# Both selective scans of a hybrid block as one unrolled stream, with a channel-major convolution in 512-token blocks and decays from broadcast running sums

## Chip, cores, metric

One Trainium2 chip, one core. The metric is the device time of one execution in microseconds (us), median over runs; lower is better. All data are float32.

## What is computed

The input has 8 sequences of 64 x 16 = 1024 tokens with 128 channels. An attention layer and a feed-forward layer come first and are not touched by the change, and a mixture of experts comes last. Between them stand two selective scans, one forward and one backward in time, on the layer-normalised tokens `u`; their outputs are added to the residual. Each scan is, cut to what matters:

```python
zxbcdt = u @ in_proj                       # 128 -> 256 (z) + 384 (x, B, C) + 4 (dt)
conv = sum(xp[:, i:i + l, :] * conv_w[:, i] for i in range(4)) + conv_b
xbc = silu(conv);  xh, Bm, Cm = split(xbc, [256, 320])
dt = softplus(dt + dt_bias);  A = -exp(A_log);  dA = dt * A
# per chunk: Acs = cumsum(dA); 4 heads of 64 channels, state of 64 x 256
Y_diag = einsum(C, B, exp(Acs[l] - Acs[s]) for s <= l, x * dt)
Y_off  = (C @ state) * exp(Acs)
state  = state * exp(Acs[last]) + B^T @ (x * dt * exp(Acs[last] - Acs))
y = Y_diag + Y_off + xh * D
yg = y * silu(z)
out = (yg * rsqrt(mean(yg ** 2) + eps) * norm_w) @ out_proj
```

The kernel uses chunks of 128 tokens (`P`), which computes the same function.

## The kernel before

`hybrid` runs the stages one after the other: `setup`, `attention`, `feed_forward`, `scan` for side 0 (forward), `scan` for side 1 (backward), `route`, `experts`. Each stage is a block with one instruction stream for each engine, written out by hand; semaphores order the engines, and the block ends with a barrier. Every engine works through its stream strictly in order, so a wait holds up all that stands behind it on that engine.

`feed_forward` writes the transposed tokens `u_t` (channels on partitions) group by group to HBM (L642), at its end the zeros at both edges of each sequence (L644, L645), and the raw step sizes to `k["dt"]`, which stays on chip.

`scan` handles 64 items (8 sequences x 8 tiles of 128 tokens), the sequences innermost, in a software pipeline of depth 3 with four items written out for each turn of the loop (`two_by_two`). At step n, stage 0 works on item n, stage 1 on item n-1, stage 2 on n-2 and stage 3 on n-3. By stage:

- Stage 0: SyncE loads the item's tokens with a halo of 3 on both sides (L952). TensorE computes the convolution as 3 channel blocks x 4 taps of matmuls with tap-scaled weights, accumulating in `ps_c` (L1019), and z in `ps_z` (L1023). ScalarE takes tanh of both (L1070, L1075), VectorE makes silu of them (L1179 to L1198). GpSimd writes `spread`, the mask times the item's `da` for each head (L1096).
- Stage 1: TensorE transposes x and B to token-major (`ps_n`), makes the product of B and C (`ps_g`, L1007) and, by a matmul of a triangle with `spread`, the sums of the decay exponents (`ps_l`, L1011). ScalarE exponentiates them (L1064). VectorE masks the product (L1161) and scales x three ways, by dt, by the remaining decay and by D (L1167). GpSimd multiplies decay and product into `weight` (L1121).
- Stage 2: TensorE multiplies weights and x (L985), C and state (L987) and B and x (L990). VectorE scales, adds and updates the state (L1148, L1151, L1155). GpSimd fades the state (L1091), adds the D term (L1109) and gates (L1114).
- Stage 3: TensorE transposes the gated y, ScalarE copies it (L1053) and squares it (L1058), GpSimd makes the reciprocal root (L1103, L1105), TensorE multiplies with `w_out` (L995), and VectorE adds the scaled result to the residual (L1174).

Within one step TensorE's order is stage 3 (transposes), stage 2, stage 3 (output), stage 1, stage 0. A float32 matmul is executed as two MATMUL instructions, a transpose as one. Each scan has its own set-up: seven weight loads, softplus of dt, tap-scaled weights, running sums, exponentials.

Of the kernel before, what the change touches and what calls it, by code (L numbers as in the profile page):

```python
# [5 lines left out]
F32 = mybir.dt.float32  # L6
ALU = mybir.AluOpType
# [3 lines left out]
P = 128  # L11
# [553 lines left out]
def feed_forward(nc, d, k):  # L565
# [14 lines left out]
    with ExitStack() as ctx:  # L580
# [14 lines left out]
        zero, pause = sb("f_zero", [P, B, HALO]), sb("f_pause", [P, 1])  # L595
# [13 lines left out]
        u_stored, edges_stored = [sem("f_u_stored0"), sem("f_u_stored1")], sem("f_edges_stored")  # L609
# [13 lines left out]
        def _(sp):  # L623
# [21 lines left out]
            sp.dma_start(d["u_t"][:, :, HALO + T:], zero[:]).then_inc(edges_stored, 16)  # L645
            sp.wait_ge(edges_stored, 32)
# [93 lines left out]
        def _(pool):  # L740
# [3 lines left out]
            pool.memset(zero[:], 0.0).then_inc(constants, 1)  # L744
            pool.wait_ge(w_loaded, 16 * WLOADS)
            pool.wait_ge(constants, 4)
# [39 lines left out]
        def _(dve):  # L786
            dve.wait_ge(w_loaded, 16 * WLOADS)
            dve.wait_ge(constants, 4)
# [68 lines left out]
def scan(nc, d, k, side):  # L857

    fwd = side == 0
    name = "L1_attn_" + DIRS[side] + "_"
    inc, exc = (k["le"], k["gt"]) if fwd else (k["ge"], k["lt"])
    pre = f"m{side}_"
    HP = HEADS * HEAD  # L870
    S = 4
    with ExitStack() as ctx:
        sb = lambda n, shape: ctx.enter_context(nc.sbuf_tensor(pre + n, shape, F32))
        sem = semaphores(nc, ctx, pre)
        ps = lambda n, shape: ctx.enter_context(nc.psum_tensor(pre + n, shape, F32))
        in_proj, conv_w = sb("in_proj", [P, IN_PROJ]), sb("conv_w", [P, CONV, TAPS])
        w_conv, rows = sb("w_conv", [P, TAPS, CONV]), sb("rows", [5, P])
        cols, half_b = sb("cols", [P, 5]), sb("half_b", [P, 3])
        w_out_in, w_out = sb("w_out_in", [P, 2, C]), sb("w_out", [P, 2, C])
        a_log, a_pos, skip = sb("a_log", [P, HEADS]), sb("a_pos", [P, HEADS]), sb("skip", [P, HEADS])  # L880
        ones, power, eps = sb("ones", [P, P]), sb("power", [P, 1]), sb("eps", [P, 1])
        size, soft = sb("size", [P, ALL, HEADS]), sb("soft", [P, ALL, HEADS])
        dt, da = sb("dt", [P, ALL * HEADS]), sb("da", [P, ALL * HEADS])
        since, until = sb("since", [P, ALL * HEADS]), sb("until", [P, ALL * HEADS])
        whole = sb("whole", [D_STATE, ALL * HEADS])
        u_t = sb("u_t", [P, 2, P + 2 * HALO])
        gate_c, gate_z = sb("gate_c", [P, 3, P]), sb("gate_z", [P, D_INNER])
        x_t = sb("x_t", [P, 2, 2, P])
        b_t, c_t = sb("b_t", [D_STATE, 2, P]), sb("c_t", [D_STATE, S, P])
        silu_z = sb("silu_z", [P, S, D_INNER])  # L890
        spread, decay = sb("spread", [P, 2, HEADS, P]), sb("decay", [P, 2, HEADS, P])
        bc, weight = sb("bc", [P, 2, P]), sb("weight", [P, 2, HEADS, P])
        b_n = sb("b_n", [P, 2, D_STATE])
        x_dt, x_until, x_skip = sb("x_dt", [P, 2, HP]), sb("x_until", [P, 2, HP]), sb("x_skip", [P, 2, HP])
        state, faded = sb("state", [D_STATE, B * HP]), sb("faded", [D_STATE, 2, HP])
        y0, y1, y2, y3 = sb("y0", [P, 2, HP]), sb("y1", [P, 2, HP]), sb("y2", [P, 2, HP]), sb("y3", [P, 2, HP])
        square, mean, rstd = sb("square", [P, HP]), sb("mean", [P, 2]), sb("rstd", [P, 2])
        y_t = sb("y_t", [P, 2, P])
        ps_c, ps_z = ps("ps_c", [P, 3, P]), ps("ps_z", [P, 512])
        ps_n, ps_g, ps_l = ps("ps_n", [P, 512]), ps("ps_g", [P, 512]), ps("ps_l", [P, HEADS, P])  # L900
        ps_y, ps_s, ps_o = ps("ps_y", [P, 2, HP]), ps("ps_s", [P, 512]), ps("ps_o", [P, 512])
        w_loaded, const, rows_turned, rows_copied, taps_made = sem("w_loaded"), sem("const"), sem("rows_turned"), sem("rows_copied"), sem("taps_made")
        soft_step, dt_made, da_made, sums_made, sums_exp, steps_made = (sem("soft_step"), sem("dt_made"), sem("da_made"), sem("sums_made"),
                                                                         sem("sums_exp"), sem("steps_made"))
        u_loaded = [sem("u_loaded0"), sem("u_loaded1")]
        conv_made, z_made, conv_tanh, z_tanh = sem("conv_made"), sem("z_made"), sem("conv_tanh"), sem("z_tanh")
        conv_gate, z_gate, conv_done, z_done = sem("conv_gate"), sem("z_gate"), sem("conv_done"), sem("z_done")
# [10 lines left out]
        def where(n):  # L918

            return n % B, n // B if fwd else TILES - 1 - n // B  # L920
# [710 lines left out]
```

## Time and profile before

| | us |
|---|---|
| median of 3 runs | 4394.26 (4388.66 to 4401.52) |
| profiled execution, span | 4397.5 |
| from the last instruction of `feed_forward` to the last of the second scan | 1061 |
| one item of a scan, in the steady part | 7.77 |
| granted TensorE clock in the steady part of the scans | 1.00 of full speed |

No time outside the span of the profiled execution is given with it; the span is 3.2 us above the median of the runs, and that one of them lies at 4401.52 shows the spread. Of the span the attention has about 2820 us, the feed-forward 260, the scans 1061, the routing and the experts 232. In the page's strip of 40 slices the scans are the slices 29 to 38.

### The profile page before, as it was taken

The page shows a single profiled execution, that of the slowest core. Times are in us where ns is not written, and L with a number is a line of the kernel's source. Part 1 is how long each engine was busy: PE and PEld are TensorE (multiplying, and loading weights), DVE is VectorE, ACT ScalarE, POOL GpSimd, SP SyncE. Part 2 cuts the span into 40 slices and gives each one's busy share as a digit, 9 for nine tenths or more (in the row PEclk, how much of TensorE's full clock was granted, in tenths as well). Part 3 has the DMA queues.
Part 4 walks back from the last instruction along what each step waited for, and adds up shares of the span by engine and source line. Part 5 has one row for each costly group of instructions (what it writes and reads, how often), then busy time and mean ns, then how long its engine had stood idle before and what let it go on. Part 6 is the DMA issues. An engine that isn't in the chain of part 4 may idle for free. (4 is left out here: it accounts for less than half of the span.)

```text
span 4397.5 us, 86315 instructions
## 1 busy us (share of the span) xinstructions
PE 4033.9 (92%) x24558; PEld 3034.5 (69%) x24558; DVE 3614.4 (82%) x6785; ACT 3081.6 (70%) x10918; POOL 3043.8 (69%) x2120
## 2 busy tenths in 40 slices
PE   6999999999999999999999999778699998999977
PEld 3776767777777777777777777645577776777645
DVE  3999999999999999999999999767466665666641
ACT  4999999999999999999999999723233332333231
POOL 1788888788878887888887888666466665666610
PEclk7999999999999999999999999988799998999968
DMA  3000000000000000000000000010000000000117
GB/s 117 20 20 14 20 14 20 14 20 14 20 20 14 20 14 20 14 20 15 19 20 14 20 14 20 15 32 29 28 9 9 9 8 20 9 9 9 35 65 257
DMA packets 94560, 118.52 MB, mean 27 GB/s; under 512 B 12034, under 2 KB 64336, under 8 KB 94352
## 3 DMA queue, kind: packets, MB, share of 16 engines
q1 hardware_dynamic: 91024, 112.13, 8.2%
q10 hardware_dynamic: 3328, 4.46, 0.3%
q14 instruction: 181, 1.48, 0.1%
q8 instruction: 27, 0.44, 0.0%
HBM read 90.84 MB, written 12.87 MB: 24 GB/s over the span
## 5 line engine op out<-in xcount | busy, mean ns | idle before, releaser
L428 POOL TENSOR_TENSOR a_s<-a_s,a_col_inv 128x1024 f32<-128x1024 f32 x512 | 1213.2, 2369 | 534.8 <-DVE a_col_inv L478 534.7
L311 PEld LDWEIGHTS a_ps_z<-a_v,a_a_t 128*128 128x128 f32 x8192 | 990.3, 193 | 415.9 <-issue 209.2
L377 ACT ACTIVATE a_s<-a_ps_s,a_minus_top 128x64 f32<-128x64 f32 x4096 | 1173.1, 420 | 134.2 <-DVE a_minus_top L459 112.8
L311 PE MATMUL a_ps_z<-a_v,a_a_t 128*128 128x128 f32 x8192 | 1014.7, 277 | 134.7 <-DVE acc L499 131.3
L423 POOL TENSOR_TENSOR a_s<-a_s,a_row_inv 128x1024 f32<-128x1024 f32 x512 | 1021.8, 1996 | 75.4 <-DVE a_row_inv L490 75.4
L472 DVE TENSOR_REDUCE a_col_sum<-a_s 128x64 f32<-128x1024 f32 x512 | 1000.0, 1953 | 2.5 <-ACT a_s L388 2.4
L325 PE MATMUL a_ps_s<-a_k_t,a_q_t 128*128 128x512 f32 x2048 | 969.8, 596 | 0.7 <-ACT a_v L359 0.7
L377 ACT ACTIVATION_READ_ACCUMULATOR a_s<-a_ps_s,a_minus_top 128x1 f32 x3072 | 823.8, 321 | 0.0
L459 DVE TENSOR_REDUCE a_minus_top<-a_ps_s 128x8 f32<-128x512 f32 x1024 | 687.0, 671 | 27.4 <-PE a_ps_s L325 27.4
L325 PEld LDWEIGHTS a_ps_s<-a_k_t,a_q_t 128*128 128x128 f32 x2048 | 373.2, 192 | 373.4 <-issue 365.8
L366 ACT ACTIVATE a_a_t<-a_ps_t 128x512 f32<-128x512 f32 x1024 | 611.8, 708 | 16.4 <-PE a_ps_t L37 15.8
L388 ACT ACTIVATE a_s<-a_s 128x1024 f32<-128x1024 f32 x512 | 603.4, 1179 | 4.4 <-POOL a_s L423 4.4
L37 PE MATMUL a_ps_t<-ident,a_s 128*128 128x128 f32 x4096 | 540.5, 276 | 0.0
L37 PEld LDWEIGHTS a_ps_t<-ident,a_s 128*128 128x128 f32 x4096 | 473.3, 143 | 0.9 <-POOL a_s L428 0.9
L1019 PEld LDWEIGHTS m_ps_c<-m_u_t,m_w_conv 128*128 128x128 f32 x3072 | 367.9, 194 | 65.3 <-issue 65.3
L482 DVE TENSOR_REDUCE a_row_sum<-a_s 128x10 f32<-128x640 f32 x512 | 390.7, 763 | 0.0
L383 ACT ACTIVATE a_s<-a_s 128x512 f32<-128x512 f32 x512 | 377.7, 738 | 0.1
L1064 ACT ACTIVATE m_decay<-m_ps_l 128x512 f32<-128x512 f32 x128 | 76.5, 598 | 421.2 <-PE m_ps_l L1011 421.2
L1019 PE MATMUL m_ps_c<-m_u_t,m_w_conv 128*128 128x128 f32 x3072 | 368.4, 277 | 2.3 <-DVE m_until L1141 2.3
L466 DVE TENSOR_TENSOR a_s<-a_ps_s,a_minus_top 128x512 f32<-128x512 f32 x512 | 346.4, 677 | 0.0
L1179 DVE TENSOR_SCALAR m_gate_c<-m_gate_c 128x384 f32<-128x384 f32 x128 | 46.2, 361 | 352.3 <-ACT m_gate_c L1070 352.3
L1070 ACT ACTIVATE m_gate_c<-m_ps_c,m_half_b 128x128 f32<-128x128 f32 x384 | 113.2, 365 | 274.1 <-PE m_ps_c L1019 274.1
(225 smaller groups left out, 5625.1 us busy)
## 6 DMA issues: line engine op xcount, KB each, us to landing
a_xs<-x_t SPq DMA_DIRECT2D x65, 512.0 KB, 3.7
ring_w<-in_L_ffn_weight SPq DMA_DIRECT2D x128, 256.0 KB, 6.8
a_ws<-w_att SPq DMA_DIRECT2D x65, 193.0 KB, 3.8
m_u_t<-u_t SPq DMA_DIRECT2D x128, 67.0 KB, 1.8
s_x_in<-in_x SPq DMA_DIRECT2D x16, 256.0 KB, 3.4
x_t<-s_x_t ACTq DMA_DIRECT2D x16, 256.0 KB, 2.9
f_x<-in_x SPq DMA_DIRECT2D x16, 256.0 KB, 2.6
u_t<-f_u_t SPq DMA_DIRECT2D x16, 256.0 KB, 2.7
```

The lines of the kernel that those rows point to most:

```text
L37: return nc.tensor.transpose(out, in_, ident)
L311: last = nc.tensor.matmul(ps_z[:, u % 4, :], a_t[:, u % 2, i, :], v[:, u // 8, i, :], start=(i == 0), stop=(i == TILES - 1))
L325: nc.tensor.matmul(ps_s[:, u % 2, half * 512:half * 512 + 512], q_t[:, par, j * P:(j + 1) * P], k_t[:, par, half * 512:half * 512 + 512], ...
L366: nc.scalar.activation(a_t[:, u % 2, 4 * half:4 * half + 4, :], ps_t[:, half, :].rearrange("p (i q) -> p i q", q=P), ACT.Copy).then_inc(tu ...
L377: last = nc.scalar.activation(s[:, u % QB, g * L:(g + 1) * L], ps_s[:, u % 2, g * L:(g + 1) * L], ACT.Exp, bias=minus_top[:, u % 2, g:g + ...
L388: nc.scalar.activation(s[:, u % QB], s[:, u % QB], ACT.Exp).then_inc(exp2, 1)
L423: pool.tensor_tensor(view, view, row_inv[:, u % 2, :, None].to_broadcast([P, F, L]), ALU.mult).then_inc(scaled1, 1)
L428: pool.tensor_tensor(view, view, col_inv[:, u % 2, None, :].to_broadcast([P, F, L]), ALU.mult).then_inc(scaled2, 1)
L459: nc.vector.tensor_reduce(minus_top[:, u % 2, cols], ps_s[:, u % 2].rearrange("p (g m) -> p g m", g=F)[:, cols, :], AX.X, ALU.max, negate= ...
L472: nc.vector.tensor_reduce(col_sum[:, u % 2], s[:, u % QB].rearrange("p (g m) -> p m g", g=F), AX.X, ALU.add).then_inc(col_summed, 1)
L482: nc.vector.tensor_reduce(row_sum[:, u % 2, 0:DVE_SUMS], s[:, u % QB].rearrange("p (g m) -> p g m", g=F)[:, 0:DVE_SUMS, :], AX.X, ALU.add) ...
L1019: last = nc.tensor.matmul(ps_c[:, j, :], w_conv[:, i, j * P:(j + 1) * P], u_t[:, par, at:at + P], start=(i == 0), stop=(i == TAPS - 1))
```

## The change

`feed_forward` keeps the transposed tokens on chip (`k["u_t"]`, a copy from one place of SBUF to another), and its stream on SyncE first issues the 14 weight loads of both scans. Both scans become one function, `scans`, with one set-up and 128 items written out, without loops. Items run in rounds of 16: four sequences (`b4`, innermost) x four chunks of one 512-token span.

- Convolution: for each span and each of three blocks of 128 channels (a "group" m; three groups for four items), TensorE projects the 515 tokens without taps into `ps_c` in two matmuls of 258 and 257 columns. The taps are applied afterwards with per-channel scalars: ScalarE makes tap 3 and the bias (`base`), VectorE the other three (`tap`), each on 512 columns; ScalarE's tanh and a VectorE instruction (`silu`) finish the group. The groups of a round are made during the round before, one in each step of which n mod 4 is not 3; the 12 groups of the first round stand ahead of the items. SyncE copies C from partitions 64 to 127 to the lower half (`move`).
- Decay: the running sums are made once, stored to HBM as rows, and for each item SyncE loads 512 of them broadcast to all partitions (`load`, 256 KB, three buffers). GpSimd subtracts them from the token's own sum (`spanned`), ScalarE applies Relu and Exp. `spread`, `ps_l` and the matmul L1011 go.
- D term: two matmuls of x and a diagonal with D start the sum in `ps_y`; the third scaling and the addition on GpSimd go.
- The scaling of x by dt and by the remaining decay moves from VectorE (from PSUM) to GpSimd (from `xn`, a copy that ScalarE makes); the product `weight` moves from GpSimd to VectorE. The factors 0.5 of silu are folded into weights, and z is made for two items at a time.

The diff, cut to its core (`...` marks what is left out):

```diff
 def feed_forward(nc, d, k):
+            load_scan_weights(sp, d, k["mw"])
...
-                    sp.dma_start(d["u_t"][:, (n - 7) // 2, half:half + 512], u_t[:, (s - 7) % 2]).then_inc(u_stored[(s - 7) % 2], 16)
+                    sp.dma_start(k["u_t"][:, (n - 7) // 2, half:half + 512], u_t[:, (s - 7) % 2]).then_inc(u_stored[(s - 7) % 2], 16)
             steps(sp, step)
-            sp.dma_start(d["u_t"][:, :, 0:HALO], zero[:]).then_inc(edges_stored, 16)
-            sp.dma_start(d["u_t"][:, :, HALO + T:], zero[:]).then_inc(edges_stored, 16)
...
+        @block.sync
+            def load(n):
+                if n >= 3:
+                    sp.wait_ge(decayed, n - 2)
+                sp.dma_start(reach[:, n % 3]..., d["sums"][side, b * TILES + c]...to_broadcast([P, HEADS * P])).then_inc(reach_loaded[n % 3], 16)
...
+        @block.tensor
+            def conv(m):
+                if m >= 1:
+                    pe.wait_ge(conv_tap, HALO * m)
+                nc.tensor.matmul(ps_c[:, FIRST:512], weights, u[:, at:at + 258], start=True, stop=True)
+                nc.tensor.matmul(ps_c[:, 512:769], weights, u[:, at + 258:at + 515], start=True, stop=True).then_inc(conv_made, 1)
...
+            for n in range(ITEMS + 3):
+                i = n - 3: wait y_gated, out_added; two transposes of y3 -> y_turned
+                i = n - 2: wait y_summed(i-1); two D matmuls; wait weighted, x_scaled; weights x x (4 matmuls); C x state -> y_made; B x x -> state_made
+                i = n - 3: wait y_copied; output (2 matmuls) -> out_made
+                n: wait x_kept(n-1); transposes -> x_turned; wait bc_masked(n-1), c_moved; B x C -> bc_made
+                even n: wait z_done; z of two items -> z_made
+                conv(group_at(n))
...
+        @block.scalar
+                i = n - 3: wait y_gated; Square -> squared; wait y_turned; Copy -> y_copied
+                base(group_at(n - 1))
+                n: wait spanned; Relu -> bounded; Exp -> decayed
+                odd n: wait z_made; Tanh of two items -> z_tanh
+                tanh(group_at(n - 1))            # waits for the group's three taps
+                n: wait x_turned; Copy of 320 columns -> x_kept
...
+        @block.gpsimd
+                n: wait reach_loaded; total - reach -> spanned
+                i = n - 1: wait x_kept; x_dt, x_until -> x_scaled
+                i = n - 3: wait squared; add, pow -> rooted
+                i = n - 1: faded = state * whole -> state_faded
+                i = n - 2: wait y_summed; y3 = y1 * silu_z -> y_gated
...
+        @block.vector
+                i = n - 1: wait bc_made; mask -> bc_masked
+                silu(group_at(n - 2))            # gate and half, both in SBUF
+                i = n - 1: wait decayed; weight = decay * bc (both in SBUF) -> weighted
+                tap(group_at(n - 1), 0)
+                i = n - 2: wait y_made; y0
+                tap(m, 1)
+                i = n - 2: y1 -> y_summed; wait state_made, state_faded; state -> state_done
+                tap(m, 2)
+                i = n - 3: wait out_made, rooted; residual -> out_added
+                odd n: wait z_tanh; silu_z of two items -> z_done
...
 def hybrid(nc, d):
-        feed_forward(nc, d, k)
-        scan(nc, d, k, 0)
-        scan(nc, d, k, 1)
+            feed_forward(nc, d, k)
+            scans(nc, d, k)
```

In the four engines' streams of `scans` the bodies of the loop over n are given in short form, one line for each piece in the order of the code, with what it waits for and what it releases; in the text a piece at step n is named by its engine and its item.

## Rows read from the trace of the kernel before

**Rows 1.** A steady window: us, busy PE, PEld, DVE, ACT, POOL, clock, DMA, GB/s

```profile
3150.00:3630.00 480.00, 479.70 (x3146) 376.81 (x3144) 299.36 (x991) 150.11 (x496) 308.84 (x433) 1.00 0.03 9
```

**Rows 2.** Timeline, TensorE in one step: start us, duration us, instructions

```profile
3404.30 2.84 PE L1019 MATMUL m_ps_c<-m_u_t,m_w_conv 128*128 128x128 f32 x24
...
3406.98 0.60 PE L1023 MATMUL m_ps_z<-m_in_proj,m_u_t 128*128 128x256 f32 x2
...
3407.42 0.38 PE L37 MATMUL m_ps_o<-ident,m_y 128*128 128x128 f32 x2
...
3407.64 1.00 PE L985 MATMUL m_ps_y<-m_x_dt,m_weight 128*128 128x64 f32 x8
...
3408.57 0.70 PE L987 MATMUL m_ps_y<-m_state,m_c_t 64*128 x2
...
3409.19 0.65 PE L990 MATMUL m_ps_s<-m_x_until,m_b_n 128*64 128x256 f32 x2
...
3409.77 0.71 PE L995 MATMUL m_ps_o<-m_w_out,m_y_t 128*128 128x128 f32 x4
...
3411.11 1.13 PE L1011 MATMUL m_ps_l<-m_spread,gt 128*128 128x512 f32 x2
...
3412.07 2.84 PE L1019 MATMUL m_ps_c<-m_u_t,m_w_conv 128*128 128x128 f32 x24
```

**Rows 3.** Groups by line, 3140 to 3630 us: busy us, mean ns, idle before

```profile
L1096 POOL TENSOR_TENSOR m_spread<-le,m_da 128x512 f32<-128x512 f32 x62 | 64.1, 1034 | 0.0
...
L1114 POOL TENSOR_TENSOR m_y<-m_y,m_silu_z 128x256 f32<-128x256 f32 x63 | 46.0, 731 | 7.1 <-POOL m_y L1109 3.3
...
L1188 DVE SCALAR_TENSOR_TENSOR m_x_t<-m_ps_c,m_cols,m_gate_c 128x128 f32<-128x128 f32 x126 | 38.1, 344 | 0.0
L1064 ACT ACTIVATE m_decay<-m_ps_l 128x512 f32<-128x512 f32 x63 | 37.7, 598 | 205.6 <-PE m_ps_l L1011 205.6
...
L1091 POOL TENSOR_TENSOR m_faded<-m_state,m_whole 64x256 f32 x60 | 36.5, 608 | 0.0
L1105 POOL TENSOR_TENSOR m_rstd<-m_rstd,m_power 128x1 f32<-128x1 f32 x62 | 34.1, 550 | 4.8
...
L1148 DVE TENSOR_TENSOR m_y<-m_ps_y,m_since 128x256 f32<-128x256 f32 x63 | 26.1, 414 | 0.0
```

**Rows 4.** Groups by line, feed-forward, 2850 to 3110 us

```profile
L810 DVE TENSOR_SCALAR f_u<-f_t,f_mean_var,f_rstd 128x128 f32<-128x128 f32 x64 | 58.3, 971 | 0.0
...
L810 DVE TENSOR_SCALAR f_t<-f_t,f_mean_var,f_rstd 128x128 f32<-128x128 f32 x64 | 17.8, 340 | 6.9 <-POOL f_rstd L764 6.9
...
L837 DVE TENSOR_TENSOR f_t<-f_ps_y,f_zb 128x512 f32<-128x512 f32 x16 | 10.7, 669 | 3.1 <-PE f_ps_y L700 3.1
```

**Rows 5.** Timeline, hand-over from GpSimd to TensorE in the last steps

```profile
4161.18 0.73 POOL L1114 TENSOR_TENSOR m_y<-m_y,m_silu_z 128x256 f32<-128x256 f32 x1
...
4161.95 0.69 PE L37 MATMUL m_ps_o<-ident,m_y 128*128 128x128 f32 x2 [1.29 <-POOL m_y L1114]
```

**Rows 6.** Timeline, ends and set-up of the stages

```profile
3103.85 0.19 DVE L852 TENSOR_TENSOR dt<-f_ps_dt,f_b_dt 128x32 f32<-128x32 f32 x1 [3.77 <-PE f_ps_dt L686]
3112.54 0.35 SPq L938 DMA_DIRECT2D m_in_proj<-in_L_attn_fwd_in_proj  x1
...
3115.48 18.07 SPq L952 DMA_DIRECT2D m_u_t<-u_t  x3
...
3127.39 5.37 PE L1019 MATMUL m_ps_c<-m_u_t,m_w_conv 128*128 128x128 f32 x24 [1.13 <-DVE m_until L1141]
...
4164.46 0.35 DVE L1174 SCALAR_TENSOR_TENSOR acc<-m_ps_o,m_rstd,acc 128x128 f32<-128x128 f32 x1 [3.41 <-POOL m_rstd L1105]
```

**Rows 7.** Busy time by window, two stretches of the routing (columns as in group 1)

```profile
4170.00:4200.00 30.00, 24.37 (x51) 8.27 (x51) 21.14 (x119) 14.32 (x24) 11.11 (x18) 0.50 0.71 261
4201.00:4219.00 18.00, 11.85 (x43) 4.47 (x44) 11.26 (x60) 13.05 (x23) 6.14 (x10) 1.00 0.00 0
```

**Rows 8.** DMA issues by line: KB each, median us to landing

```profile
f_x<-in_x SPq DMA_DIRECT2D x16, 256.0 KB, 2.6
```

More of the change, by code:

```diff
@@ L953, in _, with move @@
-            steps(sp, step)
+            def move(m):
+                side, b, part, slot, j = group(m)
+                sp.wait_ge(conv_done, m + 1)
+                if m >= 24:
+                    sp.wait_ge(y_made, ROUND * (m // 12 - 1) - 3 + slot % 4)
+                sp.dma_start(c_t[:, slot, :], bc_t[HIGH, slot, :]).then_inc(c_moved[slot], 16)
+            def load(n):
+                side, b, c, _, _ = item(n)
+                if n >= 3:
+                    sp.wait_ge(decayed, n - 2)
+                sp.dma_start(reach[:, n % 3].rearrange("p h l -> p (h l)"),
+                             d["sums"][side, b * TILES + c].rearrange("(a h) l -> a (h l)", a=1).to_broadcast([P, HEADS * P])).then_inc(reach_loaded[n % 3], 16)
@@ new lines, in _ @@
+            nc.tensor.matmul(ps_s[HIGH, :], ones[:], da[:].rearrange("p s x -> p (s x)"), start=True, stop=True).then_inc(sums_made, 1)
+            for side in range(2):
+                pe.wait_ge(sums_kept, 2 * side + 2)
+                for i in range(2):
+                    last = transpose(nc, ps_y[:, side, P * i:P * i + P], sums[:, side, i, :], k["ident"][:])
+                last.then_inc(sums_turned, 1)
+            for m in range(1, 12):
+                conv(m)
+            pe.wait_ge(w_made, 2)
@@ new lines, in _ @@
+                if n < ITEMS and n % 2 == 0:
+                    if n >= 2:
+                        pe.wait_ge(z_done, n // 2)
+                    for i in range(2):
+                        side, b, c, _, _ = item(n + i)
+                        last = nc.tensor.matmul(ps_z[:, i, :], k["u_t"][:, b, HALO + c * P:HALO + c * P + P], z_w[:, side, 0:D_INNER], start=True, stop=True)
+                    last.then_inc(z_made, 1)
+                m = group_at(n)
+                if m is not None:
+                    conv(m)
@@ L1076, in _ @@
-            steps(act, step)
+                m = group_at(n - 1)
+                if m is not None:
+                    base(m)
+                if n < ITEMS:
+                    act.wait_ge(spanned, n + 1)
+                    nc.scalar.activation(reach[:, n % 3], reach[:, n % 3], ACT.Relu).then_inc(bounded, 1)
+                    if n >= 2:
+                        act.wait_ge(weighted, n - 1)
+                    act.wait_ge(bounded, n + 1)
+                    nc.scalar.activation(decay[:, n % 2], reach[:, n % 3], ACT.Exp, scale=-1.0).then_inc(decayed, 1)
@@ L1122, in _ @@
[L1122 removed]
+                    pool.tensor_tensor(y3[:, q], y1[:, q], silu_z[:, i % 6], ALU.mult).then_inc(y_gated, 1)
         @block.vector
         def _(dve):
[L1126 to L1128 removed]
+            dve.wait_ge(w["loaded"], 16 * w["loads"])
+            nc.vector.tensor_scalar(cw[:], w["conv_w"][:], 0.5, None, ALU.mult)
@@ new lines, in _, with tap @@
+            last.then_inc(w_made, 1)
+            dve.wait_ge(taps_made, 1)
+            def tap(m, i):
+                side, b, part, slot, j = group(m)
+                if i == 0:
+                    dve.wait_ge(conv_based, m + 1)
+                else:
+                    dve.wait_ge(conv_tap, HALO * m + i)
+                nc.vector.scalar_tensor_tensor(out=half[:, m % 2], in0=taps(ps_c, side, i), scalar=cw[:, side, j, i:i + 1], in1=half[:, m % 2],
+                                               op0=ALU.mult, op1=ALU.add).then_inc(conv_tap, 1)
@@ new lines, in silu @@
+            def silu(m):
+                side, b, part, slot, j = group(m)
+                dve.wait_ge(conv_tanh, m + 1)
+                if m >= 24:
+                    dve.wait_ge(y_made, ROUND * (m // 12 - 1) - 3 + slot % 4)
+                out = x_t[:, slot, j, :] if j < 2 else bc_t[:, slot, :]
+                nc.vector.scalar_tensor_tensor(out=out, in0=gate[:, m % 2], scalar=1.0, in1=half[:, m % 2], op0=ALU.add, op1=ALU.mult).then_inc(conv_done, 1)
+            for m in range(13):
+                if m < 12:
+                    for i in range(HALO):
+                        tap(m, i)
+                if m >= 1:
+                    silu(m - 1)
@@ L1199, in _ @@
-            steps(dve, step)
+                if n >= 1 and n % 2 == 1 and n - 1 < ITEMS:
+                    p = n // 2
+                    dve.wait_ge(z_tanh, p + 1)
+                    if p >= 3:
+                        dve.wait_ge(y_gated, 2 * p - 4)
+                    at = 2 * p % 6
+                    nc.vector.scalar_tensor_tensor(out=silu_z[:, at:at + 2], in0=gate_z[:], scalar=1.0, in1=ps_z[:], op0=ALU.add, op1=ALU.mult).then_inc(z_done, 1)
 RING = 16
```

571 lines of the change are left out of this document (317 added, 254 removed).

## Prediction

> **What bounds the kernel now.** I read the strip of 40 slices first: the change touches only the feed-forward's ends and slices 29 to 38, the two scans. The table of windows then says what fills them. In a steady stretch of 480 us TensorE is busy for 479.7 us at the full clock, VectorE for 62%, ScalarE 31%, GpSimd 64% [rows 1]. A busy TensorE can still be one that waits with pipelined matmuls open, so I checked it in the timeline: one step runs from a convolution's start at 3404.30 to the next at 3412.07, 7.77 us, and its matmuls follow without a gap [rows 2]. The scans are bound by TensorE's instructions. Set-up and drains are the rest: the last feed-forward instruction starts at 3103.85, the first convolution at 3127.39, the last residual addition at 4164.46 [rows 6].
>
> **TensorE.** From the starts [rows 2], a step before costs: convolution 2.68 (24 instructions, 0.112 each), z 0.44, transposes of y 0.22, weights 0.93, C x state 0.62, B x x 0.58, output with the transposes of x and B and the B x C product 1.34, decay sums 0.96. That is 7.77. After: the decay sums (0.96) and the tapped convolution (2.68) go. The D term adds 4 instructions of the same shape as a tap, 0.45. A group of the new convolution is 4 instructions of about 257 columns; z's two of 256 take 0.44, so 0.88 a group and, three groups for four items, 0.66 an item. New sum: 7.77 - 0.96 - 2.68 + 0.45 + 0.66 = **5.24 us an item**. If nothing else held, that is the floor.
>
> **The other engines.** Widths set their prices. VectorE needs 0.34 us for 128 columns and 0.41 for 256 [rows 3], 0.67 for 512 [rows 4]; a tap is a 512-wide form of L1188, 0.344 + 384 x (0.669 - 0.414)/256 = 0.73. An item costs mask 0.34, weight 0.67, y0, y1 and state 0.41 each, residual 0.34, half of the z product 0.36, and three quarters of three taps (1.64) and of a silu (0.50): 5.1; back-to-back starts overlap by some 0.07, so about 4.5. GpSimd: the subtraction reads one real stream like L1096, 1.03; the two scalings are each like L1091 (256 columns, one broadcast), 0.61; add and pow about 0.75 (L1105 alone 0.55), fading 0.61, gating 0.73: 4.3, with hand-overs 4.6. ScalarE: 512-wide 0.60 [rows 3] for Relu, Exp, half a z tanh, three quarters of base and tanh, makes 2.4; square, two narrower copies at most 0.6 each: at most 4.2. All four engines now lie between 4.2 and 5.3, so it is the order of the waits that decides.
>
> **One round of four steps.** A hand-over costs about 0.04 us (GpSimd ends at 4161.91, TensorE starts at 4161.95) [rows 5]. Count from TensorE's transposes of y. `y_made` comes after 0.22 + 0.45 + 0.93 + 0.70 + 0.04 = 2.34. VectorE then does y0, tap 1, y1, state, tap 2: 0.34 + 0.66 + 0.34 + 0.34 + 0.74 = 2.42, so the group's taps are done at 4.8. In a step with n mod 4 = 1 TensorE is at its convolution at 4.14 but must wait for those taps, because `ps_c` is single: 4.8 + 0.88 = 5.7. With n mod 4 = 2 or 0, z (0.88 for two items) comes first: 4.14 + 0.88 + 0.88 = 5.9. With n mod 4 = 3 there is no convolution, and the next transposes wait for gated y: 2.34 + 0.34 + 0.66 + 0.41, 0.08, gating 0.73, 0.04, and VectorE some 0.2 late from its 6 us step: 4.8. The round is 5.7 + 5.9 + 4.8 + 5.9 = 22.3, or **5.6 us an item**.
>
> **The new stall.** VectorE has little slack in that round: after the last tap it does residual, z product, mask, silu, weight and tap 0 (0.27 + 0.67 + 0.22 + 0.6 + 0.6 + 0.66 = 3.0) and is ready for the next y0 at about 7.8; `y_made` is there at 5.7 + 2.34 = 8.0. Silu and weight are new kinds of instruction for the scans: two inputs in SBUF. What such company costs is bounded by the feed-forward. The same 128x128 normalisation, from SBUF to SBUF, takes 340 ns as `f_t` while GpSimd idles, and 971 ns as `f_u`, which always falls beside GpSimd's 512-wide instructions [rows 4]: 0.63 us of waiting each time. VectorE's instructions with a PSUM operand show no such split (L1188, L1148). An item has 1.75 of the new kind. From below, 0: each falls into a gap of GpSimd's. From above, 1.75 x 0.63 = 1.1 us an item, all of it on the path, as `y0` is queued behind, and TensorE and GpSimd wait for what y0 starts. GpSimd is held up in turn, 1.75 x 0.6 = 1.0 us, so its stream becomes 5.6, as long as the round. I take 0.3 (GpSimd waits for `x_kept` just when they come, and 0.2 of slack is there): **5.9 us an item**, bounds 5.3 to 6.8.
>
> The Trainium skill (SBUF - State Buffer, "SBUF: two separate sides") has the rule behind this: VectorE with two SBUF inputs, or in a two-port mode, and GpSimd take one shared port pair for a whole instruction, and the loser blocks fully. The trace agrees as far as the two-port kind goes. By that rule alone, with half a GpSimd instruction as the usual wait, the price would be nearer the upper bound; it is the first rival below.
>
> **Steps without groups.** The last round and the drain, 19 steps: TensorE 4.14 + 0.44 = 4.6, GpSimd 4.6 plus one locked weight 0.6 less some overlap. I take 5.0: 95 us (bounds 4.6 to 5.8: 87 to 110).
>
> **Set-up.** The zero stores at the feed-forward's end go; between its last instruction and the first load of the scan lie 8.7 us [rows 6], of which I keep 2.5 for the last store and the barrier, so `scans` starts at 3106.3. Its set-up has no load to wait for but both sides' sums: about the 14 us that lie between 3112.54 and 3127.39 now. Then the 12 groups of the first round stand alone. Each: matmuls at the half clock (TensorE is idle before it) 1.75, base 0.69, three dependent taps 3 x 0.79, hand-overs 0.1: 4.9, so 59 us; the last tanh and silu 1.4, filling three steps 8. Items run from about 3106.3 + 82 = 3188 (bounds: full clock and overlap 65; late sums 100). The trip of the sums through HBM, a store and a load of some 2.6 us each [rows 8] with their issues, lies beside the groups; uncovered it would cost some 6 us.
>
> The 14 weight loads stand on SyncE ahead of the feed-forward's first token load. Seven took from 3112.54 to 3115.48, 2.9 us [rows 6]; 14 put that load and all behind it back by **6 to 8 us**, I take 6.5. Loads of `reach` are issued three steps ahead, more than 14 us, and are hidden; a `move` ahead of them in SyncE's queue waits for a silu, and two steps remain. Uncovered, one load of 256 KB would add 2.6 us to an item [rows 8].
>
> **Sum.** 3106.3 + 82 + 109 x 5.9 (643) + 95 = 3926.3, against 4164.8 before: 238.5 less; with 6.5 more in the feed-forward, **232 us less**. The profiled span 4397.5 becomes 4165, and as it stands 3.2 above the median of the runs, 4162; I write 4160.
>
> **Rivals.**
> *The two vector engines block each other* (0.25). Speaking for it: 971 against 340 ns. Against: GpSimd waits inside the same step. At 6.8 us an item: 109 x 0.9 = 98 more, 4260.
> *TensorE stays the bound* (0.13), if silu and weight fall into gaps and VectorE's taps are early: 5.35 an item, 60 less, 4100.
> *ScalarE is late* (0.04): `x_kept` stands behind tanh, that behind the third tap, and GpSimd's whole step hangs on it: 7.3 an item, 4315.
> *The clock falls* (0.06), the one that ends on the other side. TensorE now has gaps. In the routing it ran 30 us at the half clock with 24.4 us busy and gaps of 0.7 us, but then 18 us at the full clock with only 11.9 us busy [rows 7]. So once up it stayed up with larger gaps than the new ones (0.1 to 0.7 of 5.9), and out of the cold prologue the first steps are wholly TensorE-bound, as at 3127, where the first convolution took 5.37 us [rows 6] and later ones 2.84 [rows 2]. If it fails, an item costs 2 x 5.24 = 10.5: all items, 128 x 4.6 = 590 more, 4750. It decides from 232/590 = 39% of the items on.
> The Trainium skill (TensorE: Matmul & The Clock Gate, "A second HAM failure mode: psum-queue depth-cycling") warns of such small idles between groups of matmuls; here group 7 shows both outcomes.
> The forecast itself, 5.5 to 6.3 an item, has 0.52, with 4110 to 4215.
>
> **Range and chances.** 4085 (TensorE-bound, quick prologue) to 4285 (full blocking, slow prologue) leaves out the clock, the late ScalarE and the tails. Faster by over 0.3%, about what runs of this kernel can tell: 0.93 (all but the clock case and a remainder); within 0.3% 0.01; slower 0.06.
>
> **What would show it.** In the changed kernel: a TensorE step with group averages 5.9 us at clock 1.00; VectorE's silu and weight last 0.67 alone and more beside GpSimd; `ps_c` matmuls wait for tap 2 in every fourth step; GpSimd busy over 75%; a cold prologue of 60 us; first feed-forward load 6.5 us later. Wrong if the clock is below 1, if Relu or Exp wait for `reach` loads, or if tables are loaded within steps (none is now).

## The result: faster, by less than half of what was forecast

The changed kernel takes 4282.55 us (median of 4 executions, 4280.42 to 4284.49) against 4393.22 us for the kernel before on the same chip (4388.66 to 4401.52): ratio 0.9742, 95% interval 0.9726 to 0.9759, so 111 us less. Forecast were 233 us less. The direction was right and the time lies at the upper end of the range.

Six rows of the strip on the changed kernel's page (each digit the busy tenth of one of 40 slices, about 107 us each):

```profile
PE   5999999999999999999999999967749999999977
PEld 3777777777777777777777777745526666667645
DVE  3999999999999999999999999957748878875441
ACT  4999999999999999999999999952325555554231
POOL 1788878787888878778788888856517877776410
PEclk7999999999999999999999999988859999997568
```

The scans are slices 30 to 38 now. In slices 31 to 36, the steps with groups, VectorE and GpSimd are at 7 or 8 tenths where they stood at 6, as forecast; the clock row has a 5 where the first groups stand alone and falls again at the scans' end. The table of windows makes that exact (columns as in group 1): the first groups, then all steps with groups, an undisturbed stretch of them, and the last round and drain.

```profile
3120.00:3213.00 93.00, 44.20 (x104) 26.74 (x104) 46.36 (x79) 30.20 (x53) 12.72 (x14) 0.52 0.10 25
3213.00:3889.00 676.00, 621.71 (x3479) 467.28 (x3477) 552.45 (x1033) 378.59 (x870) 533.30 (x759) 0.94 0.17 48
3250.00:3350.00 100.00, 91.06 (x545) 69.08 (x546) 87.50 (x164) 59.46 (x137) 84.13 (x121) 1.00 0.18 53
...
3894.00:4046.00 152.00, 150.29 (x513) 109.04 (x511) 53.69 (x117) 44.36 (x114) 79.74 (x122) 0.50 0.08 24
```

Before, TensorE had no gap and the full clock [rows 1]. Now it has 9 us of gaps in 100, and the last 152 us, in which its row is 99% busy, run wholly at the lower of the two clock levels (0.50 of 2.4 GHz).

The timeline of TensorE around a full round (start, duration, instructions, idle before) shows the steps and their waits:

```profile
3321.17 0.41 PE L37 MATMUL m_ps_o<-ident,m_y 128*128 128x128 f32 x2 [1.18 <-DVE acc L1329]
3321.41 0.61 PE L1046 MATMUL m_ps_y<-m_diag,m_x_t 128*128 128x128 f32 x4
3321.86 1.00 PE L1050 MATMUL m_ps_y<-m_x_dt,m_weight 128*128 128x64 f32 x8
3322.79 0.70 PE L1054 MATMUL m_ps_y<-m_low_high,m_bc_t 64*128 64x256 f32 x2
...
3325.34 1.13 PE L1083 MATMUL m_ps_z<-mw_in_proj,u_t_all 128*128 128x256 f32 x4
3326.30 0.60 PE L1006 MATMUL m_ps_c<-u_t_all,mw_in_proj 128*128 128x258 f32 x2
...
3327.17 0.38 PE L37 MATMUL m_ps_o<-ident,m_y 128*128 128x128 f32 x2
...
3332.21 0.70 PE L1006 MATMUL m_ps_c<-u_t_all,mw_in_proj 128*128 128x258 f32 x2 [0.83 <-DVE m_half L1262]
...
3333.18 0.38 PE L37 MATMUL m_ps_o<-ident,m_y 128*128 128x128 f32 x2
...
3339.20 0.38 PE L37 MATMUL m_ps_o<-ident,m_y 128*128 128x128 f32 x2
```

The steps with n mod 4 = 0, 1 and 2 start at 3321.17, 3327.17 and 3333.18 and take 6.00, 6.01 and 6.02 us; the one with n mod 4 = 3, which has no group, takes 5.4. A round is 23.42 us, 5.86 an item. Two waits are left in it: 0.83 us in the step with n mod 4 = 1, where the single `ps_c` waits for the third tap, and 1.18 us at the end of the step without a group.

Behind that second gap the clock falls in every third round. First the transposes after the gap, then two windows:

```profile
3368.01 0.41 PE L37 MATMUL m_ps_o<-ident,m_y 128*128 128x128 f32 x2 [1.18 <-DVE acc L1329]
...
3374.24 2.07 PE L1083 MATMUL m_ps_z<-mw_in_proj,u_t_all 128*128 128x256 f32 x4
```

```profile
3370.00:3374.00 4.00, 4.00 (x13) 2.26 (x12) 1.91 (x5) 0.69 (x2) 3.67 (x6) 0.50 0.34 98
3374.00:3378.00 4.00, 4.00 (x11) 2.94 (x11) 1.10 (x2) 0.65 (x3) 3.04 (x6) 0.50 0.00 0
...
3380.00:3384.00 4.00, 3.17 (x19) 2.03 (x19) 3.13 (x8) 1.35 (x4) 1.31 (x2) 1.00 0.19 66
```

z takes 2.07 us there instead of 1.13. The step and the next, counted between the starts of ScalarE's Exp, take 10.28 + 6.76 us instead of 6.22 + 6.02: **4.8 us for each dip**, and there are seven, every 12 items. An eighth and shorter one, 3.2 us, stands behind the first 1.18 us gap of the steady steps, at 3224.32. The rest of the steps keep 23.42 us a round: 109 x 5.855 + 7 x 4.8 + 3.2 is the whole of the 675 us in the table below.

One wait stands ahead of all this, in the first steps. ScalarE's first Relu needs the first `reach` load, and that load stands in SyncE's queue behind the four `move`s of the first round, the last of which waits for the twelfth group. It is issued at 3196.94. The copy that frees the transposes' bank (`x_kept`) stands behind Relu and Exp on ScalarE, so TensorE waits 6.66 us:

```profile
3200.93 1.04 POOL L1189 TENSOR_TENSOR m_reach<-m_total,m_reach 128x512 f32<-128x512 f32 x1 [67.92 <-DMA m_reach<-sums]
...
3202.06 0.63 ACT L1150 ACTIVATE m_reach<-m_reach 128x512 f32<-128x512 f32 x1 [6.38 <-POOL m_reach L1189]
...
3203.82 0.66 PE L37 MATMUL m_ps_n<-ident,m_x_t 128*128 128x128 f32 x2 [6.66 <-ACT m_xn L1168]
```

Where the difference to the forecast lies, in the profiled execution (span 4279.3 us; forecast for the span: 4165):

| stretch | forecast | measured | difference |
|---|---|---|---|
| attention (its last addition starts at 2850.99, before at 2843.63; not part of the change) | 0 | +7.4 | +7.4 |
| feed-forward, lengthened by | 6.5 | 7.8 | +1.3 |
| its last instruction to the first of the scans | 2.5 | 1.3 | -1.2 |
| set-up, 12 groups, three filling steps, to 3218.45 | 82 | 98.1 | +16.1 |
| 109 steps, to 3893.63 | 643 | 675.2 | +32.2 |
| 19 last steps, to 4046.22 | 95 | 152.6 | **+57.6** |
| routing and experts | 232.7 | 233.1 | +0.4 |

### The profile page after: what moved, and what is told of

Its sections match the earlier page's. It is cut to its first block and busy times, and to the rows that moved or that the text cites. A ratio compares the mean times of both kernels' runs of the same rounds, so it can differ in the third digit from the quotient of the medians.

```text
span 4279.3 us, 77907 instructions
## 1 busy us (share of the span) xinstructions
PE 3846.2 (90%) x22130; PEld 2852.2 (67%) x22130; DVE 3646.1 (85%) x5954; ACT 3214.9 (75%) x10913; POOL 3026.2 (71%) x2118
## 5 line engine op out<-in xcount | busy, mean ns | idle before, releaser
L377 ACT ACTIVATION_READ_ACCUMULATOR a_s<-a_ps_s,a_minus_top 128x1 f32 x3072 | 811.4, 310 | 0.0
L1262 DVE SCALAR_TENSOR_TENSOR m_half<-m_ps_c,m_cw,m_half 128x512 f32<-128x512 f32 x288 | 215.2, 747 | 110.4 <-ACT m_half L1105 103.3
L478 DVE RECIPROCAL a_col_inv<-a_col_sum 128x64 f32<-128x64 f32 x512 | 279.0, 545 | 0.1
L1110 ACT ACTIVATE m_gate<-m_half 128x512 f32<-128x512 f32 x96 | 60.4, 629 | 174.9 <-DVE m_half L1262 174.9
L1189 POOL TENSOR_TENSOR m_reach<-m_total,m_reach 128x512 f32<-128x512 f32 x128 | 141.7, 1107 | 68.7 <-DMA m_reach<-sums 68.7
L1227 POOL TENSOR_TENSOR m_y<-m_y,m_silu_z 128x256 f32<-128x256 f32 x128 | 92.9, 726 | 132.8 <-DVE m_y L1316 123.6
```

The source lines that it names most:

```text
L377: last = nc.scalar.activation(s[:, u % QB, g * L:(g + 1) * L], ps_s[:, u % 2, g * L:(g + 1) * L], ACT.Exp, bias=minus_top[:, u % 2, g:g + ...
```

## The experiments

Three theories stood against each other. *Clock theory*: what was lost against the forecast was lost as TensorE's clock. *Port theory*: it is the blocking between VectorE and GpSimd. *Order theory*: steps are set by the order of waits, taps above all, and TensorE's clock only fills gaps. Ratios are to the kernel before, on the same chip within each set of four. A "fill" is a product whose result nobody reads; every one of them only keeps TensorE at work.

**Fills in the last round.**

```diff
+            def fill(into):
+                nc.tensor.matmul(into, w["in_proj"][:, 0, D_INNER:D_INNER + P], k["u_t"][:].rearrange("p b t -> p (b t)")[:, 0:384], start=True, stop=True)
...
+                    if n >= ITEMS - ROUND:
+                        fill(ps_g[:, P:512])
                     pe.wait_ge(c_moved[slot], 16 * (n // ROUND // 2 + 1))
```

> The changed kernel with one added matmul of 384 columns (two MATMUL instructions, 0.65 us at the full clock, its result used by nobody) ahead of the B x C product in each of the last 16 items' steps, the steps without a convolution group. Clock theory: the last 19 steps took 152 us because TensorE ran them wholly at the half clock; with the added work the clock stays up, a step costs 5.2 to 5.6 instead of 8.58 us, and the kernel is 45 to 60 us faster than the changed one, about 4228. Order theory: without groups the chain over ScalarE and GpSimd sets these steps and the low clock is only its reflection; the added work then costs 0 to 1.3 us a step, and the time is 4282 to 4302.

Measured: 4238.55 us, ratio 0.9632 (0.9615 to 0.9648), 48 us less than the changed kernel's ratio gives on 4400. The last round in its trace:

```profile
3900.00:3950.00 50.00, 50.00 (x272) 34.14 (x272) 25.86 (x58) 22.17 (x57) 41.80 (x63) 1.00 0.17 48
```

In 50 us 272 matmuls pass at the full clock; the same window of the changed kernel reads 50.00 us busy too, with 170 matmuls at 0.50. More work made the round shorter: 5.63 us an item (5.18 and 6.09 in turn) instead of 8.58 (7.67 and 9.49). The order theory allowed no gain here.

**Fills in every step without a group.**

```diff
-                    if n >= ITEMS - ROUND:
+                    if group_at(n) is None:
```

> As the tail fill, and the same added matmul also in every step of the rounds before in which n mod 4 is 3 (27 steps more, where TensorE idles 1.2 us at the step's end). Clock theory: the seven falls of the clock in the steady part, each of which costs 4.8 us, start in just these idle stretches; they go, another 30 us or so, about 4195. Order theory: nothing is gained over the tail fill, up to 27 x 0.65 = 18 us are lost.

Measured: 4189.73 us, ratio 0.9526 (0.9507 to 0.9545), 95 us less than the changed kernel. Its steps with groups:

```profile
3213.00:3889.00 676.00, 647.77 (x3751) 477.51 (x3750) 578.24 (x1083) 400.37 (x919) 568.05 (x810) 1.00 0.18 52
```

No dip is left. The rounds are 6.22 + 6.01 + 6.01 + 5.18 = 23.42 us, to the hundredth those between the dips before: the fill cost nothing there, as it lies in the gap of 1.18 us.

**The D term left out.** This kernel leaves the term D x out of the result.

```diff
-                    for j in range(2):
-                        nc.tensor.matmul(ps_y[:, 0, j * P:(j + 1) * P], x_t[:, slot, j, cols], diag[:, side, j, :], start=(j == 0), stop=False, ...)
...
-                                         start=False, stop=True, skip_group_check=True)
+                                         start=(h == 0), stop=True, skip_group_check=True)
```

> The changed kernel without the two matmuls of the D term (0.45 us of TensorE work an item at the full clock; the D term is left out of the result). Clock theory: less work means larger idle shares, so the clock falls more often in the steady part; what the shorter steps give (at most 0.45 x 109 = 49 us) is lost again or more: 4260 to 4340, with a mean granted clock in the steady part below 0.94. Order theory: a step is shorter by what TensorE saves where it sets the step, two of four: 25 to 50 us faster than the changed kernel plus 17 in the tail, 4215 to 4240.

Measured: 4300.57 us, ratio 0.9749 (0.9705 to 0.9793): four of TensorE's instructions fewer in each of 128 items, and nothing gained. Its trace says why; TensorE's two waits of a round, and a window:

```profile
3508.43 0.70 PE L1006 MATMUL m_ps_c<-u_t_all,mw_in_proj 128*128 128x258 f32 x2 [1.10 <-DVE m_half L1260]
3520.51 0.52 PE L37 MATMUL m_ps_o<-ident,m_y 128*128 128x128 f32 x2 [1.46 <-DVE acc L1327]
```

```profile
3500.00:3600.00 100.00, 90.82 (x420) 65.14 (x421) 73.37 (x140) 51.93 (x120) 71.48 (x103) 0.83 0.14 42
```

With gaps of 1.10 and 1.46 us the clock falls in nearly every round, not in every third: one step in four takes 10.55 us instead of 5.83. The last round, which has no fill here either, is at the half clock only in part: for six items the Exp starts lie 4.94 to 5.39 us apart, and behind them 6.8 and 8.6 again.

```profile
3990.00:4000.00 10.00, 8.82 (x53) 6.15 (x53) 6.44 (x13) 5.75 (x14) 9.35 (x15) 1.00 0.17 54
```

**No blocking between the weight product and GpSimd.** The weight product reads the unmasked product from PSUM; the mask is still made but not used, so this kernel leaves the mask out of the result.

```diff
-                        pe.wait_ge(bc_masked, n)
+                        pe.wait_ge(weighted, n)
...
-... bc[:, q, None, :].to_broadcast([P, HEADS, P]) ...
+... ps_g[:, None, 0:P].to_broadcast([P, HEADS, P]) ...
```

> The changed kernel in which VectorE's weight product reads the unmasked B x C product from PSUM instead of the masked copy in SBUF (the mask is computed and not used, so the result lacks it); it then has only one SBUF input. TensorE's next B x C product waits for the weight product instead of the mask. Port theory: the weight product lasts 0.67 us instead of 1.10 and GpSimd's scalings 0.61 instead of 0.9; at an unchanged clock a round of four steps would shrink from 23.4 by up to 1 us, 10 to 28 us in all. Rival: the blocking is hidden in slack of 0.2 us a step as forecast, and a faster VectorE only widens TensorE's idle stretches: no gain, -5 to +20 us, with the clock lower than 0.94 in the steady part.

Measured: 4281.81 us, ratio 0.9726 (0.971 to 0.9742), within 0.2% of the changed kernel. The weight product (its line's count, and min/median/max in ns), first in the changed kernel, then here:

```profile
L1298 DVE TENSOR_TENSOR m_weight<-m_decay,m_bc x109: 811/1101/1106, 3216.4 to 3888.5; 128x512 f32<-128x512 f32 x109
```

```profile
L1298 DVE TENSOR_TENSOR m_weight<-m_decay,m_ps_g x108: 677/680/689, 3220.4 to 3886.6; 128x512 f32<-128x512 f32 x108
```

The blocking is real, 0.42 us for each product, and so is what it does to GpSimd (`x_until` goes from 1056 to 608 ns). Taking it away shortens no step: the starts of Exp stay 6.22, 6.01, 6.01 and 5.18 apart, and VectorE waits longer for the first tap's base, 2.22 instead of 1.87 us. The other instruction with two SBUF inputs, silu, was not changed, and it still holds up `x_dt` (median 922 ns, against 608 alone). But TensorE's only two waits of a round, 0.83 and 1.18 us, end on the third tap and on the residual addition; back from there to `y_made` VectorE's instructions follow one another without a wait and all read PSUM. So neither product lies on the path of the steady round. The port theory falls.

**Late weight loads.**

```diff
-            load_scan_weights(sp, d, k["mw"])
-
             def step(n, s, edge):
+                if edge == 0 and n == 2:
+                    load_scan_weights(sp, d, k["mw"])
```

> The changed kernel with the 14 loads of the scans' weights issued behind the feed-forward's second token load instead of ahead of its first. Queue theory: the 7.8 us that the feed-forward became longer are these loads standing in SyncE's queue, so the feed-forward's end stands 260 us behind the attention's end again and the time falls by 7 to 8 us, to 0.9725 of the kernel before (changed kernel 0.9742). Rival: the longer feed-forward comes from something else (another order of its own loads), and the time stays within 2 us.

Measured: 4268.89, 4270.03 and 4274.76 us in three executions, about 0.970 of the kernel before; a fourth took 4199.01 at a mean clock of 0.942 instead of 0.921, so no interval is given. In the trace the attention's last addition starts at 2854.92 and the feed-forward's last instruction at 3112.77: 257.9 us between them, against 268.1 with the loads ahead and 260.2 before the change. Moving them gave back 10.2 us, 2 to 3 more than expected: the queue theory holds. The odd execution is 70 us faster at a higher mean clock, in one and the same program; its trace was not kept, so where it held the clock isn't shown.

**Fills among the first groups**, with the fills of 384 columns in the steps.

```diff
             for m in range(1, 12):
+                for _ in range(4):
+                    fill(ps_o[:, 0:3 * P])
                 conv(m)
```

> The kernel with a fill product in every step without a group, and with four more fills of 384 columns ahead of each of the groups 1 to 11 of the first round, which stand alone. Clock theory: TensorE goes up to the full clock within the first groups, a group then takes 5.31 - 1.15 = 4.2 us, the first items run warm: 8 to 12 us less than with the fills in the steps alone, 0.950 of the kernel before. Rival (the chain of base and three taps sets a group whatever the clock): 3.1 us of each group are vector work, so at most 1.2 us a group is to be had; if the fills at the half clock, 5 us for four, outlast the gap of 3.9 us, groups become longer by 1 to 2 us and the kernel loses 10 to 20 us.

Measured: 4176.61 us, ratio 0.9495 (0.9469 to 0.9521), against 0.9526 without them. The two intervals overlap; the traces tell more. From the second interval between groups on a group takes 4.36 us instead of 5.31, 9.5 us in all, and the first item's Exp starts at 3190.38 instead of 3203.38 in the kernel with fills in the steps alone.

**A fill of 128 columns** instead of 384 in the steps without a group.

```diff
-... k["u_t"][:].rearrange("p b t -> p (b t)")[:, 0:384], start=True, stop=True)
+... k["u_t"][:].rearrange("p b t -> p (b t)")[:, 0:128], start=True, stop=True)
...
-                        fill(ps_g[:, P:512])
+                        fill(ps_g[:, P:P + 128])
```

> A fill product in every step without a group, but of 128 columns instead of 384: 0.2 us at the full clock instead of 0.6. If closing a part of the gap of 1.18 us is enough, the steady steps stay as with the large fill and the 19 last steps, which TensorE then sets, are shorter by up to 0.4 us each: 6 us less, 0.951 of the kernel before. If the gap has to be closed wholly, dips of the clock come back in part, each worth 4.8 us in the steady steps, and the last round runs at the half clock: 0.96 to 0.975.

Measured: 4185.99 us, ratio 0.9508 (0.9485 to 0.9531), not to be told from 0.9526 with the large fill. The rounds keep 23.42 us, without a dip; the last round goes to 4.75 and 5.67 in turn, 5.21 us an item. TensorE's waits:

```profile
3413.21 0.41 PE L37 MATMUL m_ps_o<-ident,m_y 128*128 128x128 f32 x2 [0.62 <-DVE acc L1334]
3424.25 0.70 PE L1006 MATMUL m_ps_c<-u_t_all,mw_in_proj 128*128 128x258 f32 x2 [0.83 <-DVE m_half L1267]
```

A gap of 0.62 us in place of 1.18 was enough; the one of 0.83 us stays and does no harm.

**Large fills in the steps, fills among the first groups, late loads.**

```diff
+                if edge == 0 and n == 2:
+                    load_scan_weights(sp, d, k["mw"])
...
+                for _ in range(4):
+                    fill(ps_o[:, 0:3 * P])
...
+                    if group_at(n) is None:
+                        fill(ps_g[:, P:512])
```

> All edits at once: fills in every step without a group, four fills ahead of each group of the first round, and the weight loads behind the feed-forward's second token load. If the parts add, it is 7 to 8 us less than the kernel with both kinds of fill, 0.948 of the kernel before. If the late loads arrive after the scans start, or the fills disturb them, it is no better than that.

Measured: 4175.34 us, ratio 0.9488 (0.9464 to 0.9511). The first item comes 7.1 us earlier than without the late loads, but the third interval between items takes 10.3 us instead of 7.3, since the clock rose later there; the rest is lost in the spread.

**The third tap ahead of y1 and the state**, with the fill of 128 columns.

```diff
                 if m is not None:
                     tap(m, 1)
+                    tap(m, 2)
...
-                if m is not None:
-                    tap(m, 2)
```

> The kernel with the small fill (128 columns in every step without a group), and the third tap of a group put right behind the second, ahead of y1 and the state, on VectorE. Order theory: in the steps with n mod 4 = 1 TensorE waits 0.83 us for the third tap, since ps_c is single. The tap now ends 0.7 us earlier and that wait goes; y1 and the gating come 0.75 us later, which the steps with n mod 4 = 0 and 2 hide behind the z product and the convolution. So 0.3 to 0.6 us less in one step of four: a round of 22.9 instead of 23.42, and over 28 rounds 8 to 17 us less than with the small fill alone, 0.947 to 0.949 of the kernel before. Rival (TensorE waits for the gated y instead): the next transposes start later by as much as the convolution starts earlier, and the round stays at 23.4 or grows by up to 0.7 x 3 = 2 us.

Measured: 4212.35 us, ratio 0.9568 (0.9548 to 0.9588): 0.6% slower than the same kernel with the old order. The undisturbed round is 6.46 + 5.54 + 6.20 + 5.71 = 23.91 us. TensorE's only wait:

```profile
3410.13 0.41 PE L37 MATMUL m_ps_o<-ident,m_y 128*128 128x128 f32 x2 [1.40 <-POOL m_y L1232]
```

The wait of 0.83 us for the tap is gone and its step is 0.47 us shorter, but the gated y, made by GpSimd, comes late and takes back 0.24, 0.19 and 0.53 us in the other three. The rival in the expectation was right. With this one gap of 1.40 us in place of 0.62 and 0.83 the clock also fell in five of 27 rounds of the profiled execution, at 3.2 to 6.2 us each.

**The D term left out, with the fill of 128 columns.** The result lacks D x again.

```diff
+                    if group_at(n) is None:
+                        fill(ps_g[:, P:P + 128])
...
-                    for j in range(2):
-                        nc.tensor.matmul(ps_y[:, 0, j * P:(j + 1) * P], x_t[:, slot, j, cols], diag[:, side, j, :], start=(j == 0), stop=False, ...)
...
```

> The D term's products left out, with the small fill in every step without a group. It leaves out the term D x of the result. Without the fill the kernel lacking the D term was no faster than the changed kernel, as the clock fell once in each round. Clock theory: with the clock held, the round shows what the D term costs TensorE: 22.6 us instead of 23.42, as the undisturbed steps without it had, and 4.95 us an item in the last round: 25 us less than with the small fill and the D term, 0.945 of the kernel before. If less TensorE work makes the gaps too long for a fill of 128 columns, dips stay, 4.7 us in each of 28 rounds, and it is about 0.97.

Measured: 4254.4 us, ratio 0.9685 (0.9656 to 0.9713). The forecast with the held clock was wrong, the other case of the expectation came true: the gaps are 0.90 and 1.10 us, and the clock still falls in 16 of 27 rounds. The rounds it leaves alone take 5.80 + 5.84 + 5.89 + 5.00 = 22.5 us: D costs 0.9 us a round at the full clock. In this kernel it pays for itself as cover.

**The best: fill of 128 columns, fills among the first groups, late loads; and the same with the early third tap.**

```diff
+                if edge == 0 and n == 2:
+                    load_scan_weights(sp, d, k["mw"])
...
+            def fill(into, cols):
...
+                for _ in range(4):
+                    fill(ps_o[:, 0:3 * P], 3 * P)
...
+                    if group_at(n) is None:
+                        fill(ps_g[:, P:2 * P], P)
```

> Small fill in every step without a group, four fills of 384 columns ahead of each group of the first round, and the late weight loads. Clock theory with the parts added: 6 us less in the last round than with the large fill there, 7 us less for the late loads, 12 us less in the first round: 0.9475 of the kernel before. If the smaller fill lets dips in, 0.95 or more.

> All of that, with the third tap put ahead of y1. If the order theory holds, 8 to 17 us less than the same kernel without it: 0.944 to 0.946 of the kernel before. If the gated y takes the tap's place in the chain, no less or some us more.

Measured: 4163.87 us, ratio **0.9467** (0.945 to 0.9483), against 0.9742 of the changed kernel: the lowest ratio of all, though its interval overlaps with those of the two kernels that have large fills and fills among the first groups. With the early tap 4192.85 us, ratio 0.9543 (0.9527 to 0.9559), again slower, with three falls of the clock in 27 rounds. In the trace of the best one step 3 starts 88.7 us after the scans do (98.1 in the changed kernel), the 109 steps take 638 us and the last 19 take 94, where 643 and 95 were forecast. A stretch of it:

```profile
3250.00:3350.00 100.00, 93.58 (x554) 70.56 (x554) 87.39 (x164) 60.33 (x138) 83.76 (x120) 1.00 0.19 51
```

The wait for the first `reach` load is still in it, 7.89 us on TensorE. Issuing that load ahead of the last `move` was not tried.

## Why the prediction was right in direction and wrong in size

**The step that failed stands in the clock rival**: "once up it stayed up with larger gaps than the new ones", with gaps of 0.1 to 0.7 us for the new ones, and the rule itself read from the two routing windows [rows 7]. Those are 30 and 18 us of another stage, and the 18 us at the full clock hold many gaps but no long one; the longest is 0.91 us, and this is one of 0.90:

```profile
4208.80 1.07 PE L1277 MATMUL r_ps_r<-r_u_t,r_gate_t 128*64 128x512 f32 x2 [0.90 <-ACT r_u_t L1314]
```

The new gaps are 0.83 and 1.18 us, the second longer than any in that window, and they come in every round; the clock fell eight times in the steps and stayed down through the last round. Fills in the steps gave back 95 us (0.9742 against 0.9526 on 4400), 48 of them in the last round and 47 ahead of it, where the trace's eight falls account for 37; each ratio is good to some 8 us. That is most of the 122 us between forecast and median. The rival was there, at 0.06, but priced as all or nothing (every item at 10.5 us); it came in part, so it ate half of the gain and didn't turn the sign.

- **Steady item, 5.9 us: 5.86 measured at full clock. The number held, its make-up did not.** The steps with z were forecast at 5.9 and are 6.00 and 6.02. That with n mod 4 = 1 was 5.7 and is 6.01: TensorE waits 0.83 us where 0.66 were reckoned, and the group behind it takes 0.97 instead of 0.88. That with n mod 4 = 3 was 4.8 and is 5.4: the next transposes wait not for gated y, which ends at 3320.38, but for the residual addition behind the third tap, which ends at 3321.02. Together 1.1 us a round too little, and the port's 1.2 us a round (4 x 0.3), which the experiment without it shows at nothing, made up for it. Two errors cancelled.
- **The port.** Forecast from `f_u` beside `f_t` [rows 4]: 0.67 alone and more beside GpSimd. Seen: 0.68 against 1.10 us for the weight, 0.69 for silu, which mostly got in first. The lock is there, 0.42 us a weight product where 0.63 had been read from `f_u`; its place was wrong: the base of the next tap comes later still (1.87 us of waiting in the step with n mod 4 = 1), so there is slack. The Trainium skill (SBUF - State Buffer, "SBUF: two separate sides") says that a VectorE instruction with two SBUF inputs and a GpSimd instruction that reads SBUF exclude each other for a whole instruction. The pair of kernels agrees: with one operand of the weight product in PSUM its extra 0.42 us and those of `x_until` are gone.
- **Steps without groups, 5.0 us (bounds 4.6 to 5.8): 8.58 at the half clock**, outside the bounds, as these held for the full clock alone. With the clock held it is 5.21. This is the term that was mis-sized most, 57.6 us.
- **The start, 82 us: 98.1.** Set-up 12.9 (forecast 14). Twelve groups at 5.31 instead of 4.9, 5 us more. The three filling steps: 21 us instead of 9.4. Of these 6.7 are TensorE's wait for the first `reach` load; "beside the groups" was true for the store of the sums, but not for the load behind the `move`s. The remainder ran at the half clock, which rose only in the fourth step. So "the first steps are wholly TensorE-bound" holds only from 3206.75 on, and the sign "Relu or Exp wait for `reach` loads" came once.
- **Weight loads, 6.5 us: 7.8**, and 10.2 by moving them. The first token load is issued at 2865.39, 14.4 us after the attention's last addition, where 7.0 lay between before.
- **The gap before the scans, 2.5 us: 1.3.** In the steady steps loads of `reach`, tables and a late ScalarE cost nothing.

The Trainium skill (TensorE: Matmul & The Clock Gate, "A second HAM failure mode: psum-queue depth-cycling") warns of short idles between groups of matmuls that bring the clock down again and again. The changed kernel agrees, with 1.18 us of idle and 4.8 us for each fall. It was quoted beside the rival and outweighed by two windows of an unlike stage; it deserved the larger chance.

**What stays open.** In the last round TensorE's row is busy for 150 of 152 us at the half clock and the clock doesn't come back; with one product of 384 or of 128 columns more in each step it stays up. Yet with less work, without the D term, it came back for six items without any fill. Which property of that round keeps it down was not tried. Nor does any run tell why some executions of one program lose the clock and another keeps it.

## What to carry to other kernels

A change that takes work off the bounding TensorE leaves gaps, and the gaps have a price of their own: look in the timeline for idle stretches of about 1 us that come back each round, and try a product nobody reads in them before trusting the sum. A chain forecast at the full clock holds only if the clock is forecast too, and the last round needs a forecast of its own, as the work that covered the gaps runs out there. A load that is needed first must not stand in its queue behind a transfer that waits. And a total that comes out right is no proof of its terms: only undoing one at a time showed that the port cost nothing.

## What the runs showed of the hardware

- Less work was no faster: without the D term 0.9749 against 0.9742 with it, as the clock fell in nearly every round. More work was faster: fills took 95 us off.
- A "busy" row is no sign of the full clock: 50.00 us busy of 50 hold 170 matmuls at 0.50 in the changed kernel and 272 with the fill.
- With gaps of 0.62 and 0.83 us a round the clock held for 112 items; with 0.83 and 1.18 it fell in every third round; with 1.10 and 1.46 in nearly every one; with 0.90 and 1.10 in 16 of 27; with a single one of 1.40 in five and in three of 27. The length of the longest gap alone does not order these.
- VectorE's weight product takes 1101 ns with both operands in SBUF and 680 ns with one in PSUM, beside the same GpSimd work.
